# One column group in place of two in a line-by-line 2D convolution recurrence

## The chip, the cores and the metric

The kernel runs on one core of a Trainium2 chip. The metric is the device time of one execution in microseconds. "PE" is TensorE (the matrix engine, with its weight loads listed apart as "PEld"), "DVE" is VectorE, "ACT" ScalarE, "POOL" GpSimd.

## The reference

Four layers run on a map `x` of shape (4, 128, 56, 56): batch, channels, rows, columns. The change lies in layer 1, which adds to `x` four passes of a recurrence over the lines of its group-normalised map. Cut to what matters:

```
def _conv1d(x, w):
    return conv_general_dilated(x, w, window_strides=(1,), padding=((4, 4),))   # 9 taps, 128 -> 128 channels

def _propagate(x, w, axis, reverse):
    ...
    def step(prev, cur):
        new = cur + relu(_conv1d(prev, w))
        return (new, new)
    _, outs = scan(step, xm[0], xm[1:])
    ...

x = _propagate(x, w_down, 2, False)
x = _propagate(x, w_up, 2, True)
x = _propagate(x, w_right, 3, False)
x = _propagate(x, w_left, 3, True)
```

Each pass ("direction") takes 55 steps, one after the other: line i+1 becomes itself plus the relu of a 9-tap convolution of line i along the line. The lines are rows of the map in directions 0 and 1 and columns of the map in directions 2 and 3. The four batches don't depend on each other. All arithmetic is float32.

## The kernel before

The program is a sequence of stages. Each stage is a block with one instruction list per engine, with barriers between blocks, so that nothing of one stage overlaps another. Layer 0 (a selective scan) takes the first half of the span, layer 1 a tenth, layers 2 and 3 (attention and mixtures of experts on tokens) the rest.

In layer 1, `line_messages_layer` (L1769) keeps the whole map in SBUF as `maps`, [128 channels, 4 batches, 64, 64]: 56 by 56 values within a border of zeros 4 wide. A batch's map is 16 KiB in a partition. One step along a row is 4 bytes, one step down a column is 256 bytes. `scnn_stage` (L397) is called once for each direction.

`line(g, at, first)` is line number `at` of the two batches of group g, 56 values of each, beginning at position `first` of the padded line: 112 moving columns in two runs of 56. In directions 0 and 1 the values of a run lie side by side; in directions 2 and 3 they lie 256 bytes apart.

- PE (L421 to L428) runs a hardware loop over the 55 steps. In each, for group 0 and then group 1, it waits for that group's last update (`updated[g]`) and issues nine matmuls (L427), tap t with the 128x128 weights `wdir[:, t, :]` on the line moved by t, summed in PSUM bank g of `sums`. The addresses depend on the loop's register, so a small register instruction stands before each matmul. In the trace each float32 matmul has two weight loads and two matmul records: 36 records a step, 7920 in all four directions.
- DVE (L430 to L440) runs the same loop: for each group it waits for `convolved[g]` and then does line i+1 += max(sums, 0) in one instruction (L439, 112 elements a partition). Two small memsets of `mark` (L434) stand ahead of the loop and give the first `updated`.

So while DVE updates one group, PE convolves the other. The other engines have nothing in this stage but its barriers. The order of work here is set by the two loops as written; there is no planner.

Of the kernel before, what the change touches and what calls it, by code (L numbers as in the profile page):

```python
# [5 lines left out]
ALU = mybir.AluOpType  # L6
# [5 lines left out]
P = 128  # L12
HW = 56
# [15 lines left out]
B = 4  # L29
# [21 lines left out]
def opened(nc, ctx, stage):  # L51

    def sb(name, shape, dt=F32):
        return ctx.enter_context(nc.sbuf_tensor(f"{stage}_{name}", shape, dt))

    def ps(name, shape, dt=F32):
        return ctx.enter_context(nc.psum_tensor(f"{stage}_{name}", shape, dt))
    return sb, ps, Sems(nc, ctx, stage)
# [338 lines left out]
def scnn_stage(nc, y, wdir, direction):  # L397

    rows, reverse = direction < 2, direction % 2 == 1
    PAD = 4  # L400
    with ExitStack() as ctx:
        sb, ps, sem = opened(nc, ctx, f"sp{direction}")
        sums = ps("sums", [P, 2, 512])
        mark = sb("mark", [P, 2])
        convolved = [sem("convolved0"), sem("convolved1")]
        updated = [sem("updated0"), sem("updated1")]

        def line(g, at, first):
            pair = y[:, 2 * g:2 * g + 2, :, :]
            if rows:  # L410
                return pair[:, :, bass.ds(at, 1), first:first + HW].rearrange("p b r w -> p b (r w)")
            return pair.rearrange("p b r w -> p b w r")[:, :, bass.ds(at, 1), first:first + HW].rearrange("p b r w -> p b (r w)")

        def place(i, ahead):

            if reverse:
                return i * -1 + (PAD + HW - 1 - ahead)
            return i + (PAD + ahead)

        with nc.Block() as block:  # L420
            @block.tensor  # L421
            def _(pe):
                with pe.Fori(0, HW - 1) as i:
                    for g in range(2):
                        pe.wait_ge(updated[g], i + 1)
                        for t in range(9):
                            m = pe.matmul(sums[:, g, 0:2 * HW], wdir[:, t, :], line(g, place(i, 0), t), start=(t == 0), stop=(t == 8))  # L427
                        m.then_inc(convolved[g], 1)  # L428

            @block.vector  # L430
            def _(dve):
                for g in range(2):

                    dve.memset(mark[:, g:g + 1], 0.0).then_inc(updated[g], 1)  # L434
                with dve.Fori(0, HW - 1) as i:
                    for g in range(2):
                        cur = line(g, place(i, 1), PAD)
                        dve.wait_ge(convolved[g], i + 1)
                        dve.scalar_tensor_tensor(out=cur, in0=sums[:, g, 0:2 * HW].rearrange("p (b w) -> p b w", b=2), scalar=0.0,  # L439
                                                 in1=cur, op0=ALU.max, op1=ALU.add).then_inc(updated[g], 1)  # L440
        sem.clear()


# [1325 lines left out]
def line_messages_layer(nc, w, x1, x2, scnn_w):  # L1769

    with ExitStack() as ctx:
# [10 lines left out]
        for direction in range(4):  # L1782
            scnn_stage(nc, pad, wdir[:, direction, :, :], direction)
# [89 lines left out]
```

## Time and profile before

| | |
|---|---|
| median of 3 runs | 12889.56 us (12885.74 to 12897.25) |
| profiled execution, its own time | 12893.82 us |
| its span, first to last instruction | 12892.2 us |
| mean granted TensorE clock | 0.808 of full speed |
| PE busy | 9153.5 us (71%) |
| DVE busy | 9181.4 us (71%) |
| directions 0 to 3 of layer 1 | 6683.2 to 7897.9 us of the span |
| line 427 matmul records | 7920, 1209.1 us busy |
| line 439 updates | 440, 181.2 us busy |

Stages of the whole program have quite different limits, so the shares of the span say little about this one: the stretch from 6683 to 7898 us has to be read by itself. A record's duration on PE is from its start to its modelled end and overlaps with the next record; the pace of PE is the time between starts, which is a stretch divided by the records in it.

### The profile page before, as it was taken

To read this page: it belongs to the slowest core of one execution; us is meant where nothing else is said; L and a number is where in the kernel's file an instruction comes from. 1 tells how busy PE (TensorE), PEld (TensorE's weight loads), DVE (VectorE), ACT (ScalarE), POOL (GpSimd) and SP (SyncE) were. 2 spreads that over 40 slices of the span, in tenths; PEclk is the share of its full clock that TensorE was granted. 3 is DMA by queue.
4 is the path that set the end of the run, shared out by engine and by line. 5 is a ranking of instruction groups with operands and counts; after the bars stand their busy time and mean duration, and the time that the engine had idled before them with its cause. 6 is when DMAs were issued, how large, how long until landed. Compare 5 with 4: busy or idle time off the path is not lost. (4 is left out here: it accounts for less than half of the span.)

```text
span 12892.2 us, 112606 instructions
## 1 busy us (share of the span) xinstructions
PE 9153.5 (71%) x30176; PEld 5396.4 (42%) x30176; DVE 9181.4 (71%) x9297; ACT 5316.3 (41%) x8680; POOL 7014.2 (54%) x3984
## 2 busy tenths in 40 slices
PE   5766666676666766667769998989898984535345
PEld 2333333333323333233349997555555572212122
DVE  6999869999689996899951111546363626797878
ACT  3655535555355553555510002646464611121211
POOL 4999849999399993899920000010101006383754
PEclk6888868888688887788889998989898965656566
DMA  3444425444254442444410000000000030000000
GB/s 123 185 180 180 150 95 190 182 180 167 80 192 180 181 175 77 184 181 180 181 65 0 0 0 25 0 13 0 13 0 13 0 106 17 13 0 13 1 12 5
DMA packets 211018, 1140.91 MB, mean 88 GB/s; under 512 B 23673, under 2 KB 31809, under 8 KB 198186
## 3 DMA queue, kind: packets, MB, share of 16 engines
q1 hardware_dynamic: 210602, 1136.40, 23.8%
q8 instruction: 135, 2.21, 0.1%
q14 instruction: 281, 2.30, 0.1%
HBM read 998.23 MB, written 138.08 MB: 88 GB/s over the span
## 5 line engine op out<-in xcount | busy, mean ns | idle before, releaser
L834 PE MATMUL sc_ps_y<-sc_g,ident 128*128 128x512 f32 (+1 forms) x4096 | 1819.2, 572 | 1132.2 <-POOL sc_g L726 945.0
L828 PE MATMUL sc_ps_y<-sc_g,ident 128*128 128x512 f32 (+1 forms) x4096 | 1878.3, 588 | 575.2 <-POOL sc_g L720 322.7
L726 POOL TENSOR_TENSOR sc_g<-sc_h,sc_rows 128x784 f32<-128x784 f32 x1024 | 1894.0, 1850 | 113.0 <-DVE sc_h L815 94.7
L720 POOL TENSOR_TENSOR sc_g<-sc_h,sc_rows 128x784 f32<-128x784 f32 x1024 | 1902.6, 1858 | 38.4 <-DVE sc_h L801 29.8
L834 PEld LDWEIGHTS sc_ps_y<-sc_g,ident 128*128 128x128 f32 x4096 | 788.2, 208 | 2086.6 <-POOL sc_g L726 1271.8
L828 PEld LDWEIGHTS sc_ps_y<-sc_g,ident 128*128 128x128 f32 x4096 | 862.0, 224 | 1546.6 <-issue 843.6
L815 DVE TENSOR_TENSOR_SCAN sc_h<-sc_a,sc_state,sc_ps_b 128x784 f32<-128x784 f32 x768 | 1417.7, 1846 | 63.7 <-issue 3.6
L712 POOL TENSOR_TENSOR sc_dbu<-sc_pair,sc_rows 128x784 f32<-128x784 f32 x684 | 1273.4, 1862 | 72.3 <-DMA sc_rows<-scan_rows 72.3
L754 ACT COPY sc_ps_b<-sc_rows 128x784 f32<-128x784 f32 x1024 | 836.5, 817 | 953.2 <-DVE sc_h L815 948.8
L427 PE MATMUL sp_sums<-maps,w_scnn 128*128 x7920 | 1209.1, 322 | 8.6 <-DVE sp_mark L434 8.6
L427 PEld LDWEIGHTS sp_sums<-maps,w_scnn 128*128 128x128 f32 x7920 | 1208.1, 200 | 9.3 <-issue 9.3
L742 ACT ACTIVATE sc_ps_a<-sc_pair,w_A 128x784 f32<-128x784 f32 x684 | 627.9, 918 | 1010.0 <-DVE sc_h L801 870.8
L806 DVE TENSOR_TENSOR sc_ps_b<-sc_pair,sc_ps_b 128x784 f32<-128x784 f32 x1024 | 979.5, 957 | 0.0
L748 ACT ACTIVATE sc_a<-sc_pair,w_A 128x784 f32<-128x784 f32 x1024 | 955.3, 933 | 0.0
L801 DVE TENSOR_TENSOR_SCAN sc_h<-sc_ps_a,sc_state,sc_dbu 128x784 f32<-128x784 f32 x512 | 934.2, 1825 | 0.0
L439 DVE SCALAR_TENSOR_TENSOR maps<-sp_sums,maps 128x112 f32 x440 | 181.2, 412 | 1030.7 <-PE sp_sums L427 1030.7
L207 POOL TENSOR_TENSOR lna_diag<-ident,lna_rstd 112x448 f32<-112x448 f32 x28 | 25.9, 934 | 1569.2 <-DVE lna_rstd L231 1569.1
L1034 PE MATMUL rb_score<-xn_parts,rb_key 128*112 128x448 f32 x2352 | 729.9, 421 | 62.1 <-ACT rb_prob L1056 54.3
L1384 PE MATMUL ca_ps_t<-ident,ca_head_out 112*128 112x112 f32 x112 | 50.2, 449 | 955.4 <-DVE ca_head_out L1447 955.4
L1027 PE MATMUL rb_acc<-rb_prob,rb_val 112*128 112x448 f32 x1568 | 708.1, 541 | 0.0
L1086 DVE TENSOR_TENSOR rb_prob<-rb_prob,inv_row 112x448 f32<-112x448 f32 x784 | 490.0, 625 | 287.4 <-ACT rb_prob L1056 283.7
L1020 POOL COPY rb_val<-xt 112x128 f32 (+1 forms) x112 | 51.4, 459 | 1068.6 <-PE rb_acc L1027 1068.6
(297 smaller groups left out, 16604.2 us busy)
## 6 DMA issues: line engine op xcount, KB each, us to landing
sc_rows<-scan_rows SPq DMA_DIRECT2D x1024, 784.0 KB, 4.0
scan_steps<-pr_pair SPq DMA_DIRECT2D x128, 784.0 KB, 3.2
sc_pair<-scan_steps SPq DMA_DIRECT2D x64, 1568.0 KB, 7.8
ex_up<-in_w SPq DMA_DIRECT2D x16, 1024.0 KB, 5.0
ex_down<-in_w SPq DMA_DIRECT2D x16, 1024.0 KB, 5.3
xb<-in_x SPq DMA_DIRECT2D x8, 1568.0 KB, 6.7
scan_rows<-pr_xd SPq DMA_DIRECT2D x16, 392.0 KB, 5.7
x_after_layer<-so_res SPq DMA_DIRECT2D x28, 224.0 KB, 1.9
```

The source lines that it names most:

```text
L427: m = pe.matmul(sums[:, g, 0:2 * HW], wdir[:, t, :], line(g, place(i, 0), t), start=(t == 0), stop=(t == 8))
L712: pool.tensor_tensor(dbu[:, i % AHEAD, :], pair_at(s, 0, 1), rows[:, s % ROWS, 0, :], ALU.mult).then_inc(dbu0_ready, 1)
L720: pool.tensor_tensor(g[:, s % PRODS, 0, :], h[:, s % HIDDEN, 0, :], rows[:, s % ROWS, 1, :], ALU.mult).then_inc(g0_ready, 1)
L726: pool.tensor_tensor(g[:, s % PRODS, 1, :], h[:, s % HIDDEN, 1, :], rows[:, s % ROWS, 1, :], ALU.mult).then_inc(g1_ready, 1)
L748: act.activation(a[:, s % GROWN, :], pair_at(s, 1, 0), ACT.Exp, scale=w["A"][:, k, 1, n:n + 1]).then_inc(a1_ready, 1)
L754: act.copy(ps_b[:, 0:CH], rows[:, s % ROWS, 0, :]).then_inc(b_ready, 1)
L801: dve.tensor_tensor_scan(h[:, s % HIDDEN, 0, order], decay, input_, state[:, k, n, 0:1] if c else 0.0, ALU.mult, ALU.add).then_inc(h0_read ...
L806: dve.tensor_tensor(ps_b[:, 0:CH], pair_at(s, 1, 1), ps_b[:, 0:CH], ALU.mult).then_inc(dbu1_ready, 1)
L815: dve.tensor_tensor_scan(h[:, s % HIDDEN, 1, order], a[:, s % GROWN, order], ps_b[:, 0:CH][:, order], state[:, k, n, 1:2] if c else 0.0, A ...
L828: m = pe.matmul(ps_y[:, 0, lo:hi], w["ident"][:, :], g[:, s % PRODS, 0, lo:hi], start=(n == 0), stop=(n == NST - 1))
L834: m = pe.matmul(ps_y[:, 1, lo:hi], w["ident"][:, :], g[:, s % PRODS, 1, lo:hi], start=(n == 0), stop=(n == NST - 1))
L1034: m = pe.matmul(score[0:BT, 0:SUB], key[:, r, a, :], xn[:, b, cut(c)], start=(n == 0), stop=(n == 2))
```

## The change

The two groups become one. `line(at, first)` is now the line of all four batches, 224 moving columns in four runs of 56. A step is nine matmuls (L421 of the new kernel) of 224 columns and one update (L429) of 224 elements a partition, with one pair of semaphores. `sums` alternates between its two banks from step to step. The loops are written out by Python, so all addresses are constants, the register instructions and the loop branches are gone, and so are the memsets of `mark`; PE does not wait ahead of its first step.

```
-        mark = sb("mark", [P, 2])
-        convolved = [sem("convolved0"), sem("convolved1")]
-        updated = [sem("updated0"), sem("updated1")]
+        convolved, updated = sem("convolved"), sem("updated")
...
-                with pe.Fori(0, HW - 1) as i:
-                    for g in range(2):
-                        pe.wait_ge(updated[g], i + 1)
-                        for t in range(9):
-                            m = pe.matmul(sums[:, g, 0:2 * HW], wdir[:, t, :], line(g, place(i, 0), t), start=(t == 0), stop=(t == 8))
-                        m.then_inc(convolved[g], 1)
+                for i in range(HW - 1):
+                    if i:
+                        pe.wait_ge(updated, i)
+                    for t in range(9):
+                        m = pe.matmul(sums[:, i % 2, 0:B * HW], wdir[:, t, :], line(place(i), t), start=(t == 0), stop=(t == 8))
+                    m.then_inc(convolved, 1)
...
-                with dve.Fori(0, HW - 1) as i:
-                    for g in range(2):
-                        cur = line(g, place(i, 1), PAD)
-                        dve.wait_ge(convolved[g], i + 1)
-                        dve.scalar_tensor_tensor(out=cur, in0=sums[:, g, 0:2 * HW].rearrange("p (b w) -> p b w", b=2), scalar=0.0,
-                                                 in1=cur, op0=ALU.max, op1=ALU.add).then_inc(updated[g], 1)
+                for i in range(HW - 1):
+                    cur = line(place(i + 1), PAD)
+                    dve.wait_ge(convolved, i + 1)
+                    dve.scalar_tensor_tensor(out=cur, in0=sums[:, i % 2, 0:B * HW].rearrange("p (b w) -> p b w", b=B), scalar=0.0,
+                                             in1=cur, op0=ALU.max, op1=ALU.add).then_inc(updated, 1)
```

On PE, the loop of direction 0 in the kernel before, its first matmuls, the turn to the second group and its end ("ISA" is a register instruction; what stands in brackets is the semaphore that is waited for):

```order
L421 UNCONDITIONAL_BRANCH [waits barrier_Pool_Activation_PE_DVE_SP_release]
L423 UNCONDITIONAL_BRANCH
L423 ISA
L427 ISA [waits sp0_updated0]
L427 MATMUL sp_sums<-maps,w_scnn 128x112
...
L427 ISA [waits sp0_updated1]
L427 MATMUL sp_sums<-maps,w_scnn 128x112
...
L423 REGISTER_ALU
L423 COMPARE_AND_BRANCH
```

and the same place in the changed kernel:

```order
L92 UNCONDITIONAL_BRANCH
L415 UNCONDITIONAL_BRANCH [waits barrier_Pool_Activation_PE_DVE_SP_release]
L421 MATMUL sp_sums<-maps,w_scnn 128x224 x9
L421 MATMUL sp_sums<-maps,w_scnn 128x224 [waits sp0_updated]
L421 MATMUL sp_sums<-maps,w_scnn 128x224 x8
...
L414 UNCONDITIONAL_BRANCH
```

Eighteen matmuls of 112 columns between two waits on the same group became nine of 224 columns, and the work of the other group that stood between a group's last matmul and its next first one is gone: the first matmul of each step now waits for the update that follows the matmul just ahead of it.

On DVE, the loop of direction 0 before:

```order
L434 MEMSET sp_mark 128x1 x2
L435 UNCONDITIONAL_BRANCH
L435 ISA
L439 ISA [waits sp0_convolved0]
L439 SCALAR_TENSOR_TENSOR maps<-sp_sums,maps 128x2x56
L439 ISA [waits sp0_convolved1]
L439 SCALAR_TENSOR_TENSOR maps<-sp_sums,maps 128x2x56
```

and all of directions 0 and 1 in the changed kernel:

```order
L424 UNCONDITIONAL_BRANCH [waits barrier_Pool_Activation_PE_DVE_SP_release]
L429 SCALAR_TENSOR_TENSOR maps<-sp_sums,maps 128x4x56 [waits sp0_convolved] x55
L414 UNCONDITIONAL_BRANCH
L424 UNCONDITIONAL_BRANCH [waits barrier_Pool_Activation_PE_DVE_SP_release]
L429 SCALAR_TENSOR_TENSOR maps<-sp_sums,maps 128x4x56 [waits sp1_convolved] x55
```

Two updates of 2x56 elements a step became one of 4x56. Nothing outside `scnn_stage` is changed.

## Rows read from the trace of the kernel before

**Rows 1.** The page: span, busy shares, PE's granted clock in 40 slices

```profile
span 12892.2 us, 112606 instructions
...
PE 9153.5 (71%) x30176; PEld 5396.4 (42%) x30176; DVE 9181.4 (71%) x9297; ACT 5316.3 (41%) x8680; POOL 7014.2 (54%) x3984
...
PEclk6888868888688887788889998989898965656566
```

**Rows 2.** Windows by engine (PE, PEld, DVE, ACT, POOL, clock): directions 0 and 1, then 2 and 3

```profile
6683.00:7130.00 447.00, 444.23 (x3960) 443.88 (x3960) 60.51 (x222) 0.00 (x0) 0.00 (x0) 1.00 0.00 0
7130.00:7898.00 768.00, 764.86 (x3960) 764.17 (x3960) 120.93 (x224) 0.00 (x0) 0.00 (x0) 1.00 0.00 0
```

**Rows 3.** Waits of the tile `sp_sums` (us in total, times)

```profile
  PE sp_sums L427: 1030.7, 440
...
  DVE sp_mark L434: 8.6, 4
```

**Rows 4.** Windows of line 427 alone (PE, PEld, clock): inside directions 0 and 2

```profile
6700.00:6900.00 200.00, 200.00 (x1793) 200.00 (x1793) 1.00 0.00 0
7150.00:7350.00 200.00, 200.00 (x1038) 200.00 (x1037) 1.00 0.00 0
```

**Rows 5.** Line 427 inside direction 0, then inside direction 2 (ns min/median/max)

```profile
L427 PE MATMUL sp_sums<-maps,w_scnn x1793: 272/273/276, 6699.8 to 6899.9; 128*128 x200
...
L427 PE MATMUL sp_sums<-maps,w_scnn x1038: 367/370/371, 7149.7 to 7350.0; 128*128 x173
```

**Rows 6.** Lines of line 289, a convolution by nine matmuls in layer 0

```profile
L289 PE MATMUL cv_sums<-cv_pad,cv_diag x11: 538/538/539, 61.6 to 65.3; 128*128 128x448 f32 x11
L289 PEld LDWEIGHTS cv_sums<-cv_pad,cv_diag x10: 189/189/189, 61.9 to 65.3; 128*128 128x128 f32 x10
```

**Rows 7.** Timeline of PE in the scan: start us, us, instructions

```profile
420.13 1.48 PE L834 MATMUL sc_ps_y<-sc_g,ident 128*128 128x512 f32 x4
421.44 1.48 PE L828 MATMUL sc_ps_y<-sc_g,ident 128*128 128x512 f32 x4
```

**Rows 8.** Line 517, which reads its moving columns 224 bytes apart

```profile
L517 PE MATMUL pr_banks<-u,w_xproj x6: 901/902/903, 170.6 to 174.2; 128*128 128x392 f32 x6
```

**Rows 9.** Timeline of PE at the start of direction 1, then of direction 2

```profile
6907.74 4.49 PE L427 MATMUL sp_sums<-maps,w_scnn 128*128 x38 [1.64 <-DVE sp_mark L434]
...
7130.69 3.52 PE L427 MATMUL sp_sums<-maps,w_scnn 128*128 x17 [1.60 <-DVE sp_mark L434]
```

**Rows 10.** The update, line 439, inside direction 0, then inside direction 2

```profile
L439 DVE SCALAR_TENSOR_TENSOR maps<-sp_sums,maps x99: 273/275/275, 6701.2 to 6898.2; 128x112 f32 x99
...
L439 DVE SCALAR_TENSOR_TENSOR maps<-sp_sums,maps x57: 379/564/590, 7152.0 to 7346.6; 128x112 f32 x57
```

**Rows 11.** Timeline of the last update of direction 3

```profile
7897.52 0.38 DVE L439 SCALAR_TENSOR_TENSOR maps<-sp_sums,maps 128x112 f32 x1 [2.89 <-PE sp_sums L427]
```

**Rows 12.** Line 582: an update of the same kind, unit step, 784 elements

```profile
L582 DVE SCALAR_TENSOR_TENSOR pr_pair<-pr_banks,pr_soft x32: 973/975/976, 106.5 to 272.9; 128x784 f32<-128x784 f32 x32
```

**Rows 13.** Timeline of a group normalisation, with constant addresses

```profile
6677.86 0.59 PE L117 MATMUL gn_ps_mean<-gn_mv,group 128*128 128x1 f32 x2 [7.31 <-DVE gn_mv L100]
6678.49 0.16 DVE L102 COPY gn_mean<-gn_ps_mean 128x1 f32<-128x1 f32 x1 [0.68 <-PE gn_ps_mean L117]
...
6678.88 0.22 DVE L106 SCALAR_TENSOR_TENSOR gn_spread<-gn_dev,gn_mv 128x1 f32<-128x1 f32 x1
6679.15 0.50 PEld L119 LDWEIGHTS gn_ps_var<-gn_spread,group 128*128 128x128 f32 x2 [0.79 <-DVE gn_spread L106]
```

**Rows 14.** Windows by engine in the scan; PE's timeline between the first two

```profile
420.00:440.00 20.00, 13.24 (x36) 5.97 (x35) 19.57 (x15) 12.65 (x19) 20.00 (x12) 1.00 0.45 161
440.10:443.40 3.30, 3.30 (x7) 1.50 (x5) 3.30 (x3) 1.60 (x4) 3.30 (x3) 0.50 0.71 243
400.00:700.00 300.00, 208.79 (x482) 95.82 (x480) 294.44 (x210) 181.32 (x264) 294.11 (x163) 0.88 0.49 180
...
439.18 2.14 PE L834 MATMUL sc_ps_y<-sc_g,ident 128*128 128x512 f32 x4 [2.01 <-POOL sc_g L726]
```

More of the change, by code:

```diff
@@ L403, in scnn_stage, with line, place @@
         sums = ps("sums", [P, 2, 512])
-        mark = sb("mark", [P, 2])
-        convolved = [sem("convolved0"), sem("convolved1")]
-        updated = [sem("updated0"), sem("updated1")]
-        def line(g, at, first):
-            pair = y[:, 2 * g:2 * g + 2, :, :]
-            if rows:
[L411 to L418, printed above, removed]
+        convolved, updated = sem("convolved"), sem("updated")
+        def line(at, first):
+            if rows:
+                return y[:, :, at:at + 1, first:first + HW].rearrange("p b r w -> p b (r w)")
+            return y.rearrange("p b r w -> p b w r")[:, :, at:at + 1, first:first + HW].rearrange("p b r w -> p b (r w)")
+        def place(i):
+            return PAD + HW - 1 - i if reverse else PAD + i
         with nc.Block() as block:
@@ L422, in _ @@
             def _(pe):
-                with pe.Fori(0, HW - 1) as i:
-                    for g in range(2):
-                        pe.wait_ge(updated[g], i + 1)
-                        for t in range(9):
-                            m = pe.matmul(sums[:, g, 0:2 * HW], wdir[:, t, :], line(g, place(i, 0), t), start=(t == 0), stop=(t == 8))
-                        m.then_inc(convolved[g], 1)
+                for i in range(HW - 1):
[4 more added lines that the diff above has]
+                    m.then_inc(convolved, 1)
             @block.vector
             def _(dve):
-                for g in range(2):
-                    dve.memset(mark[:, g:g + 1], 0.0).then_inc(updated[g], 1)
-                with dve.Fori(0, HW - 1) as i:
-                    for g in range(2):
-                        cur = line(g, place(i, 1), PAD)
-                        dve.wait_ge(convolved[g], i + 1)
-                        dve.scalar_tensor_tensor(out=cur, in0=sums[:, g, 0:2 * HW].rearrange("p (b w) -> p b w", b=2), scalar=0.0,
-                                                 in1=cur, op0=ALU.max, op1=ALU.add).then_inc(updated[g], 1)
+                for i in range(HW - 1):
[3 more added lines that the diff above has]
+                                             in1=cur, op0=ALU.max, op1=ALU.add).then_inc(updated, 1)
         sem.clear()
```

## The prediction

> **What bounds the kernel now.** The page comes first: PE and DVE are each busy for 71% of the span [rows 1]. That is an average over stages with different limits, so the stage that is changed is read alone. The windows over its four directions show PE and its weight loads busy the whole time, DVE 14 to 16%, nothing else at all, and a granted clock of 1.00, which is 2.4 GHz [rows 2]. The waits agree: DVE waits 1030.7 us for the sums, PE only 8.6 us for DVE, in four waits at the starts of directions [rows 3]. So the stage goes at the pace of PE, and the update of one group is hidden under the convolution of the other. What is asked of the change is what a step's matmuls cost in the new form, and what it costs that nothing covers the update.
>
> The pace of PE is a stretch by its records: 200 us / 1793 = 0.1116 us in direction 0, 200 / 1038 = 0.1927 us in direction 2 [rows 4]. A step has 36 records: **4.016 us where lines are rows, 6.936 us where lines are columns**. The work is the same, the matmuls too; only the step between moving elements differs, 4 bytes or 256.
>
> **The matmuls, lines along rows.** A step has 18 records of 224 columns in place of 36 of 112. Is a record's 0.1116 us its columns or its weight load? Line 289 is the nearest row: also nine taps, 128x128 float32 weights loaded for each record, runs of 56 elements that start at any place in a padded line, full clock. Its 448 columns go at (65.3 - 61.6) / 10 = 0.37 us [rows 6]. In the scan, two records of 512 and two of 272 columns take 421.44 - 420.13 = 1.31 us [rows 7]: 0.835 ns a column. At that price 112 columns would need 0.094 us, less than 0.1116, so at 112 columns something else, the load, sets the pace, and the columns lie under it; at 448 the load lies under the columns. For 224 I take 224 x 0.835 ns + 2 ns = **0.189 us**, well inside these rows. The ends: 0.187, and 0.223 if the 0.1116 us were all columns. This is the change's gain: 18 x 0.189 = 3.40 us in place of 4.016.
>
> The Trainium skill, "TensorE: Matmul & The Clock Gate", Part 3, has a rule against this: a weight load overlaps a running matmul only where it goes to another row group, and here all 128 rows are used. Were load and columns one after the other, a record would take 0.112 + 0.189 = 0.301 us and the stage 18 x 0.112 x 220 = 444 us more than by my sum. Rows 6 speak against it, where loads of 0.189 us fit ten times into records 0.37 us apart; I weigh it as a rival with 0.01.
>
> **The matmuls, lines along columns.** Here 112 columns take 0.1927 us, which neither the load (0.1116) nor the array (0.094) explains: it is the reading of elements that lie far apart. Line 517 shows the same with 392 columns 224 bytes apart: (174.2 - 170.6) / 5 = 0.72 us a record, 1.84 ns a column [rows 8], against 1.72 here. So the price goes by columns, and doubling them doubles it: I take 2 x 0.1927 = **0.385 us**, as the pitch of 256 bytes stays. The ends: 0.38 if some 5 ns of a record are fixed, 0.412 at 1.84 ns a column. A step's 18 records take 6.94 us: **the larger matmul gains nothing here**.
>
> **The update, now uncovered.** It takes 0.275 us for 112 elements by rows [rows 10] and 0.975 us for 784 in line 582 [rows 12]: 1.04 ns an element over a fixed 0.158. For 224: **0.392 us**; ends 0.38 and 0.55 (twice the old one). By columns most take 0.564 us, a few 0.379 [rows 10], and the very last, with PE at rest, 0.38 [rows 11]. In the new kernel PE is always at rest then, so I start from 0.38: 0.222 over the fixed part, 1.98 ns an element, for 224 **0.602 us**; ends 0.50 (the added elements at the row price) and 1.13 (twice 0.564).
>
> **The hand-overs.** After the last matmul record starts, it must end. Its duration is 0.273 us at a pace of 0.112 and 0.370 at 0.193 [rows 5], and 0.538 at 0.376 for 448 columns [rows 6]: pace + 0.16 by rows, + 0.177 by columns, so 0.35 and 0.562 us now. From there to DVE takes 0.04 us (6677.86 + 0.59 to 6678.49), from DVE to the first weight load 0.05 (6678.88 + 0.22 to 6679.15) [rows 13], both with constant addresses as the changed kernel has them. The first record of a burst is longer, as nothing covers its load: 38 records took 4.49 us in direction 1, where 37 x 0.1116 + 0.273 = 4.40 are expected, so 0.09; 17 took 3.52 in direction 2, where 16 x 0.1927 + 0.370 = 3.45, so 0.07 [rows 9].
>
> **The sum of a step.** By rows: 0.05 + 0.09 + 17 x 0.189 + 0.35 + 0.04 + 0.392 = **4.135 us**, against 4.016: +0.119, and for 110 steps +13 us. By columns: 0.05 + 0.07 + 17 x 0.385 + 0.562 + 0.04 + 0.602 = **7.869 us**, against 6.936: +0.933, for 110 steps +103 us. The old kernel also had one uncovered start and one uncovered last update in each direction, outside its steps by my count, with the memsets and loop set-up: about 0.6 to 0.9 us each, so some 3 us come off. The register instructions and branches that go were on PE's and DVE's queues while PE ran without a gap, so their removal is worth nothing beyond the hand-over prices above. The written-out loops are 1980 matmuls of program to be fetched where 72 stood in loops, in a stage in which no data moves: nothing, unless PE shows gaps inside a burst.
>
> Total: +113 us against the profiled execution's own 12893.8: 13006.8. The median of the runs lies 4.3 us below that execution, so I forecast **13002 us**. The sensitivity: 1 ns on either record price is 18 x 110 = 2.0 us, 0.1 us on an update 11 us.
>
> **Rivals.**
>
> 1. *Faster, by the column directions.* If 0.1927 us were only in small part a price by columns, and the added 112 cost what they cost by rows (0.094), a record would take 0.287 us: a step 17 to 18 x 0.098 = 1.75 us less, 110 steps -193 us, in all 12810 us. For it: the trace has no record of 224 columns at this pitch, and 0.1927 us is one point, from which no slope can be read. Against it: rows 8, where 392 columns take 0.72 us. It decides the sign where a record costs under 0.385 - 113 / 1980 = 0.328 us. Chance 0.05.
> 2. *The clock falls.* PE would rest 0.05 + 0.04 + 0.392 = 0.48 us in each step by rows, 0.69 by columns, where it had no gap at all. At 1.2 GHz the row directions' records would take 0.373 us, 0.184 more, if the clock were low all the time: 18 x 0.184 x 110 = 364 us. By columns 0.385 us is above 0.373, so little is lost there. The scan shows what such rests do: PE was granted 1.00 for 20 us while busy 13.2 of them, and it fell to 0.50 right behind a rest of 2.01 us [rows 14]; over 300 us there the mean was 0.88, so the clock was low for 0.24 of the time. With that share: +88 us, 13090 us. The rests of the changed kernel are a quarter to a third as long as the one ahead of the fall. The Trainium skill, same page, "A second HAM failure mode", tells of a clock that goes up and down when PE idles shortly between groups of matmuls; by that it would be this case. Chance 0.06, nearly all below 13180.
> 3. *No difference.* A record price by columns of 0.32 to 0.34 us, between rival 1 and rows 8: 12890 us. Chance 0.02.
> 4. The serial load above: 13446 us, chance 0.01.
>
> That the change doesn't do what it says is excluded by the order of instructions: nine matmuls of 224 columns, each group of nine behind a wait for the update.
>
> **How the numbers follow.** The forecast has 0.86. Its own spread: the record by columns 0.38 to 0.412 gives -10 to +53 us, the record by rows at most +67 but likely within 5, the updates -11 to +17 by rows and -11 to +58 by columns, the hand-overs 0.05 us a step either way, 11 us. These don't all go one way; I take 12965 to 13085. To leave out no more than two in ten, with the nearer half of rival 2, the range is **12960 to 13100 us**. A difference of 0.2% (26 us) is about what a measurement of this kernel can tell from none. Faster by more: rival 1, 0.05. Within: 0.03. Slower: 0.86 + 0.06 less what falls within, so 0.92.
>
> **What would show it.** Windows inside the new directions: by rows 18 records a step of 4.13 us (0.189 apart within a burst), by columns 0.385 apart, step 7.87; a duration of the update of 0.39 and 0.60 us; waits of PE for DVE 216 times, 0.48 and 0.69 us each, where there were four; directions 0 and 1 some 455 us together, 2 and 3 some 866; granted clock 1.00. It is wrong if records by columns are clearly under 0.33 us apart, if PE's clock is below 1.00 in directions 0 and 1, or if a stage outside layer 1 has changed.

## The result, and the profile after

The changed kernel takes 12994.83 us (median of 4 runs, 12980.67 to 13011.77), the kernel before 12887.65 us (median of 4, 12879.27 to 12897.25): a ratio of 1.0084, 95% interval 1.0068 to 1.0100. It is slower by 107 us; the forecast was 13002 against 12889.6, slower by 112.

The page of the changed kernel; compare [rows 1]:

```profile
span 12996.9 us, 98722 instructions
...
PE 9130.4 (70%) x26216; PEld 5026.0 (39%) x26216; DVE 9109.9 (70%) x9069; ACT 5315.4 (41%) x8680; POOL 7015.8 (54%) x3984
...
PEclk6888868888688886888889887989898965656566
```

Windows by engine of the changed kernel: the program ahead of the four directions, the directions, and all behind them (PE, PEld, DVE, ACT, POOL, then the granted clock):

```profile
0.00:6682.00 6682.00, 4453.78 (x10248) 2076.60 (x10248) 5893.53 (x4452) 3496.91 (x4826) 5508.87 (x3032) 0.83 0.44 160
6682.00:8004.10 1322.10, 1187.26 (x3960) 844.19 (x3960) 112.12 (x220) 0.00 (x0) 0.00 (x0) 0.88 0.00 0
8004.10:12996.90 4992.80, 3489.38 (x12008) 2105.18 (x12008) 3104.28 (x4397) 1818.50 (x3854) 1506.89 (x952) 0.74 0.05 15
```

What lies ahead ends at 6682 us, in the kernel before at 6683; what lies behind takes 4992.8 us, before 12892.2 - 7898 = 4994.2. So what lies outside moved by 1 to 2 us, and the stage takes 1321.7 us from its first matmul to its last update in place of 1214.7: **+107.0 us, the whole difference** (the two profiled spans are 104.7 us apart, the medians 107.2). The same windows, directions 0 and 1 and then 2 and 3, answer to [rows 2]:

```profile
6682.40:7145.70 463.30, 409.01 (x1980) 365.56 (x1979) 43.10 (x110) 0.00 (x0) 0.00 (x0) 0.99 0.00 1
7146.10:8004.10 858.00, 777.95 (x1980) 478.27 (x1980) 69.03 (x110) 0.00 (x0) 0.00 (x0) 0.82 0.00 0
```

PE was busy for 99% of the stage and is now for 88% by rows and 91% by columns. The waits of the tile, against [rows 3] (the last line is PE's own wait):

```profile
L421 PEld LDWEIGHTS sp_sums<-maps,w_scnn x3960: 186/190/338, 6682.1 to 8002.2; 128*128 128x128 f32 x198
L421 PE MATMUL sp_sums<-maps,w_scnn x3960: 350/553/742, 6682.1 to 8002.6; 128*128 128x224 f32 x198
L429 DVE SCALAR_TENSOR_TENSOR maps<-sp_sums,maps x220: 391/508/629, 6688.6 to 8003.2; 128x224 f32<-128x224 f32 x110
...
  PE sp_sums L421: 1210.3, 220
  DVE maps L429: 375.6, 432
...
  PE sp_sums L421: 130.0, 216
```

DVE, which never was the bound, waits for PE as ever. New is that PE waits 130.0 us for the update, 216 times (54 steps in each of four directions); the larger number for the same waits, 245.6 us, is that of the weight loads, which end earlier than their matmuls. One step by rows (the second of direction 1) and one by columns (the second of direction 2), from the timeline: start us, us, engine, instructions, in brackets the idle time ahead:

```profile
6919.08 0.39 DVE L429 SCALAR_TENSOR_TENSOR maps<-sp_sums,maps 128x224 f32<-128x224 f32 x1 [4.41 <-PE sp_sums L421]
6919.52 3.35 PEld L421 LDWEIGHTS sp_sums<-maps,w_scnn 128*128 128x128 f32 x18 [0.83 <-DVE maps L429]
6919.52 3.69 PE L421 MATMUL sp_sums<-maps,w_scnn 128*128 128x224 f32 x18 [0.48 <-DVE maps L429]
6923.25 0.39 DVE L429 SCALAR_TENSOR_TENSOR maps<-sp_sums,maps 128x224 f32<-128x224 f32 x1 [3.79 <-PE sp_sums L421]
6923.70 1.44 PEld L421 LDWEIGHTS sp_sums<-maps,w_scnn 128*128 128x128 f32 x8 [0.83 <-DVE maps L429]
```

```profile
7153.16 0.63 DVE L429 SCALAR_TENSOR_TENSOR maps<-sp_sums,maps 128x224 f32<-128x224 f32 x1 [7.97 <-PE sp_sums L421]
...
7153.84 7.06 PE L421 MATMUL sp_sums<-maps,w_scnn 128*128 128x224 f32 x18 [0.72 <-DVE maps L429]
...
7160.94 0.63 DVE L429 SCALAR_TENSOR_TENSOR maps<-sp_sums,maps 128x224 f32<-128x224 f32 x1 [7.15 <-PE sp_sums L421]
...
7161.62 4.78 PE L421 MATMUL sp_sums<-maps,w_scnn 128*128 128x224 f32 x12 [0.72 <-DVE maps L429]
```

A step by rows goes from 6919.52 to 6923.70: 4.18 us, of which PE's burst of 18 records is 3.69 and its rest 0.48. By columns it goes from 7153.84 to 7161.62: 7.78 us, a burst of 7.06 and a rest of 0.72. Against 4.016 and 6.936 us before [rows 4]. The durations, inside direction 1 and inside direction 2, answer to [rows 5, 10]:

```profile
L421 PE MATMUL sp_sums<-maps,w_scnn x863: 350/352/457, 6929.7 to 7130.0; 128*128 128x224 f32 x173
```

```profile
L421 PE MATMUL sp_sums<-maps,w_scnn x463: 553/557/637, 7149.5 to 7349.8; 128*128 128x224 f32 x155
```

The pace follows from a burst: a first record is about 0.10 us longer by rows, so (3.69 - 0.352 - 0.10) / 17 = 0.190 us; (7.06 - 0.557 - 0.07) / 17 = **0.378 us** by columns, where two old records took 0.385.

The granted clock is 0.99 in directions 0 and 1, but **0.82 in directions 2 and 3**, where it had been 1.00. It alternates there between 0.50 and 1.00. Two stretches within bursts of direction 2, one at each level (line 421 alone: PE, PEld, clock), hold the same number of records:

```profile
7162.20:7165.50 3.30, 3.30 (x11) 2.63 (x10) 0.50 0.00 0
7170.00:7173.30 3.30, 3.30 (x11) 1.74 (x10) 1.00 0.00 0
```

Over the whole of direction 2 the records start 0.379 us apart at either level, so the lower clock costs these matmuls nothing.

### The profile page after: what moved, and what is told of

Same layout as the page of the kernel before. It is cut to its first block and busy times, and to the rows that moved or that the text cites. A ratio compares the mean times of both kernels' runs of the same rounds, so it can differ in the third digit from the quotient of the medians.

```text
span 12996.9 us, 98722 instructions
## 1 busy us (share of the span) xinstructions
PE 9130.4 (70%) x26216; PEld 5026.0 (39%) x26216; DVE 9109.9 (70%) x9069; ACT 5315.4 (41%) x8680; POOL 7015.8 (54%) x3984
## 5 line engine op out<-in xcount | busy, mean ns | idle before, releaser
L421 PE MATMUL sp_sums<-maps,w_scnn 128*128 128x224 f32 x3960 | 1187.3, 460 | 136.9 <-DVE maps L429 130.0
L421 PEld LDWEIGHTS sp_sums<-maps,w_scnn 128*128 128x128 f32 x3960 | 844.2, 218 | 479.3 <-DVE maps L429 245.6
L429 DVE SCALAR_TENSOR_TENSOR maps<-sp_sums,maps 128x224 f32<-128x224 f32 x220 | 112.1, 510 | 1210.3 <-PE sp_sums L421 1210.3
```

What stands on the lines that cost most here:

```text
L421: m = pe.matmul(sums[:, i % 2, 0:B * HW], wdir[:, t, :], line(place(i), t), start=(t == 0), stop=(t == 8))
```

## The experiments

The lengths of "the four directions" below run from the first matmul to the last update of the stage. Where two kernels have the same direction, its length repeats within 2 us (two groups by rows: direction 0 takes 223.3 to 224.8 us in five traces, direction 1 221.6 to 223.4), whereas whole runs of one kernel scatter by 16 to 31 us. So a kernel that was run once is read by the stage.

### Written-out loops alone

Two groups as before, loops in Python, constant addresses, no `mark`:

```
-                with pe.Fori(0, HW - 1) as i:
+                for i in range(HW - 1):
                     for g in range(2):
-                        pe.wait_ge(updated[g], i + 1)
+                        if i:
+                            pe.wait_ge(updated[g], i)
...
-                with dve.Fori(0, HW - 1) as i:
+                for i in range(HW - 1):
```

> Two groups of 112 columns as before, but with written-out loops and constant addresses. My theory: in the kernel before PE never waits for the loops, so the four directions take what they took, 1214.7 us within 2 us, and the whole 12888 us within 10. Rival (the written-out loops are part of the loss, by the fetching of a longer program): gaps appear inside bursts of PE, the directions take 20 us or more longer. Rival (they are a gain that hides part of the loss): the directions take 10 us or more less.

Measured: the four directions take 1214.3 us (before: 1214.7), the whole 12892.6 against 12889.5 for the kernel before. Its waits, as [rows 3]:

```profile
  PE sp_sums L427: 1033.1, 440
...
  PEq L44: 6.7, 4
```

PE waits for no update. Neither rival holds: while PE has no gap, the loops are free, and so is the longer program. None of the loss comes from writing the loops out.

### One group, in loops

`pair = y`, one `g`, 224 columns, everything else as before:

```
-            pair = y[:, 2 * g:2 * g + 2, :, :]
+            pair = y
...
-                    for g in range(2):
+                    for g in range(1):
...
-                            m = pe.matmul(sums[:, g, 0:2 * HW], wdir[:, t, :], line(g, place(i, 0), t), start=(t == 0), stop=(t == 8))
+                            m = pe.matmul(sums[:, g, 0:B * HW], wdir[:, t, :], line(g, place(i, 0), t), start=(t == 0), stop=(t == 8))
```

> One group of 224 columns, but in hardware loops with register addresses. My theory: the register instructions stand now on the path between PE's last matmul and DVE, and between DVE and PE's first: 0.15 us in place of 0.04 and about 0.15 to 0.2 in place of 0.05, so 0.2 to 0.25 us more in each of 220 steps than in the changed kernel: directions 1366 to 1377 us, whole 13040 to 13050. Rival (the register instructions still run ahead of the waits, as they did with two groups): within 5 us of the changed kernel's 1321.7.

Measured: directions 1370.3 us, inside the 1366 to 1377 of my theory; the whole 13066.4, 16 us above its range. (24 us more than in the changed kernel lie behind the stage and 5 less ahead of it, where the two kernels are the same; I don't know their cause.) The timeline of a step by rows:

```profile
6988.96 3.69 PE L427 MATMUL sp_sums<-maps,w_scnn 128*128 x18 [0.73 <-DVE maps L439]
6992.84 0.39 DVE L439 SCALAR_TENSOR_TENSOR maps<-sp_sums,maps 128x224 f32 x1 [4.04 <-PE sp_sums L427]
...
6993.39 3.69 PE L427 MATMUL sp_sums<-maps,w_scnn 128*128 x18 [0.74 <-DVE maps L439]
```

and the windows of its directions 0 and 1, then 2 and 3:

```profile
6677.10:7165.50 488.40, 407.53 (x1980) 364.85 (x1980) 42.80 (x112) 0.00 (x0) 0.00 (x0) 1.00 0.00 0
7167.00:8047.50 880.50, 777.90 (x1980) 478.74 (x1980) 68.66 (x111) 0.00 (x0) 0.00 (x0) 0.82 0.00 0
```

The burst is the 3.69 us of the changed kernel; DVE begins 0.19 us after it in place of 0.04, and PE 0.16 after DVE in place of 0.05: a step of 4.43 us. So the written-out loops of the change are what keeps its loss small: with the grouping, the register instructions that carry the waits are on the path, and removing them is worth 1370.3 - 1321.7 = 48.6 us. (The changed kernel also alternates between two PSUM banks, which this one doesn't. No run has the two apart, but both wait for the update in each step whatever the bank.) The two halves of the change are +155.6 us for the grouping alone, and -48.6 for the loops once the grouping is there, 0 without it.

### No dependency

```
-                    if i:
-                        pe.wait_ge(updated, i)
+                    if i > 1:
+                        pe.wait_ge(updated, i - 1)
...
-                        m = pe.matmul(sums[:, i % 2, 0:B * HW], wdir[:, t, :], line(place(i), t), start=(t == 0), stop=(t == 8))
+                        m = pe.matmul(sums[:, i % 2, 0:B * HW], wdir[:, t, :], line(place(0), t), start=(t == 0), stop=(t == 8))
```

> The changed kernel, but every step convolves the first line, so that PE has no need to wait for the update just ahead (it waits for the one before that, for its PSUM bank). It leaves out the recurrence. My theory: the whole exposed part goes and the pace of records stays: steps of 18 x 0.1895 = 3.41 us by rows and 18 x 0.3785 = 6.81 us by columns, directions about 1128 us, whole about 12800. Rival (records of 224 columns in a long row run slower than in bursts, or the update disturbs PE's reads): directions above 1150 us.

Measured: directions 1136.6 us, under the 1150 of the rival, whole 12816.6; windows of directions 0 and 1 and of 2 and 3:

```profile
6680.40:7061.00 380.60, 379.22 (x1980) 373.95 (x1980) 42.67 (x109) 0.00 (x0) 0.00 (x0) 0.99 0.00 1
7063.00:7817.00 754.00, 752.25 (x1980) 410.17 (x1978) 71.65 (x110) 0.00 (x0) 0.00 (x0) 1.00 0.00 0
```

1980 records in 380.6 us and in 754.0 us: 0.192 and 0.381 us apart, 1 to 2 ns more than I put in, which is the 8 us between 1136.6 and 1128. The exposed part of the changed kernel is thus 1321.7 - 1136.6 = 185.1 us (462.4 - 380.2 = 82.2 by rows, 857.0 - 754.1 = 102.9 by columns), and what the larger matmul saves without it is 1214.7 - 1136.6 = 78.1 us: 445.1 - 380.2 = 64.9 by rows and 765.9 - 754.1 = 11.8 by columns. **78 us gained, 185 us given back.** And at a granted clock of 1.00 the column records are no faster than the changed kernel's at 0.82.

The update by columns shows something else. PE reads line 0 all along here, and the updates of lines 1, 2 and 3 take longer than all others:

```profile
L429 DVE SCALAR_TENSOR_TENSOR maps<-sp_sums,maps x3: 1060/1061/1061, 7069.5 to 7083.2; 128x224 f32<-128x224 f32 x3
...
L429 DVE SCALAR_TENSOR_TENSOR maps<-sp_sums,maps x51: 625/630/632, 7090.0 to 7432.0; 128x224 f32<-128x224 f32 x51
```

The others take 0.63 us beside PE's reads, as the changed kernel's updates do with PE at rest. Lines 0 to 3 lie in the same four floats of each row of the map, the first of which stands at position 4. The next experiment comes back to this.

### Another row pitch

```
-        pad = ctx.enter_context(nc.sbuf_tensor("maps", [P, B, 64, 64], F32))
+        pad = ctx.enter_context(nc.sbuf_tensor("maps", [P, B, 64, 68], F32))
```

> The kernel before with a row pitch of 68 elements (272 bytes) in the maps in place of 64 (256 bytes). Theory A (the price of a column read is that each element lies in another short piece of memory, whatever the pitch): directions 2 and 3 keep 0.193 us a record, 382.5 us each. Theory B (it is a conflict of the pitch of 256 bytes, a power of two): records fall towards 0.112 us, directions 2 and 3 towards 222 us each, whole about 12570. Theory C (a pitch that is no power of two is dearer, as the 1.84 ns a column of line 517 at 224 bytes would have it): 0.206 us a record, 408 us each, whole about 12940.

Measured: directions 2 and 3 take 398.0 us each, the whole 12924.5 against 12889.5. Line 427 inside direction 2, and the update there:

```profile
7150.00:7350.00 200.00, 200.00 (x999) 200.00 (x999) 1.00 0.00 0
```

```profile
L439 DVE SCALAR_TENSOR_TENSOR maps<-sp_sums,maps x56: 354/356/359, 7151.5 to 7350.0; 128x112 f32 x56
```

A record takes 200 / 999 = 0.200 us. None of the three is met in its number. Theory B falls: it is no conflict of the power of two. The price is there at each distance tried, and differs a little: 1.72 ns a column at 256 bytes, 1.79 at 272, 1.84 at 224 [rows 8]. Rows 8 alone don't show that last price: the granted clock there was 0.55, and at half clock even this line's records with unit step are 0.653 us apart, 1.67 ns a column. But at full clock the records with 224 bytes between elements still start 0.721 us apart and those with unit step 0.329. These are the first and the second of the following rows; from 194.4 us on and all through the second the granted clock is 1.00:

```profile
L517 PE MATMUL pr_banks<-u,w_xproj x3: 901/902/902, 193.6 to 195.1; 128*128 128x392 f32 x3
...
L517 PE MATMUL pr_banks<-u,w_xproj x5: 492/492/493, 95.9 to 97.2; 128*128 128x392 f32 x5
```

What does go with 272 bytes is the slow update: 0.356 us in each case, where at 256 bytes most took 0.564 beside PE's reads [rows 10]. And at 256 bytes not all are slow: every eighth update of directions 2 and 3 takes 0.38 us, though PE reads beside it as ever. It is the one update in eight whose line enters a new group of four floats while PE still reads the other group's line before it. With the three slow updates of the missing dependency this points to the four floats as the cause: by this reading DVE is held up where both engines are in the same four floats of rows 256 bytes apart, and not merely by PE's reading. No run tries it by itself. Under PE's pace that was worth nothing.

### Columns laid side by side

Between directions 1 and 2 the maps are copied, transposed, into a second set; `scnn_stage` treats all four directions as rows; the last addition reads the copy transposed.

```
+        turned = ctx.enter_context(nc.sbuf_tensor("turned", [P, B, 64, 64], F32))
...
+            def turn(eng, copy, b):
+                copy(turned[:, b, 4:60, 4:60], pad[:, b, 4:60, 4:60].rearrange("p r w -> p w r"))
...
+        for direction in range(2, 4):
+            scnn_stage(nc, turned, wdir[:, direction, :, :], direction)
...
-                        dve.tensor_tensor(v, v, pad[:, b, 4:60, 4:60], ALU.add).then_inc(added, 1)
+                        dve.tensor_tensor(v, v, turned[:, b, 4:60, 4:60].rearrange("p w r -> p r w"), ALU.add).then_inc(added, 1)
```

DVE copies two batches, ScalarE and GpSimd one each; GpSimd sets the second maps to zero beside DVE's memset of the first.

> The kernel before, but between directions 1 and 2 the maps are copied into a second, transposed set of maps, so that columns lie side by side too; the last addition reads them back transposed. My theory (the 0.193 us a record of directions 2 and 3 are the price of moving elements 256 bytes apart): directions 2 and 3 take 222 us each in place of 383, which is 322 us less; the copy costs 10 to 20 us, the slower last addition some 10: whole 12585 to 12610. Rival (the price has to do with what directions 2 and 3 are otherwise, weights or place in memory): no gain there, whole 12910 to 12925.

Measured: 12605.4 us (median of 4, 12584.7 to 12607.2) against 12888.3 (median of 7): a ratio of 0.9776, 95% interval 0.9760 to 0.9793, inside the range of my theory. The windows of directions 0 and 1, then 2 and 3, and the timeline of the copy:

```profile
6680.60:7128.70 448.10, 445.75 (x3960) 445.41 (x3960) 60.37 (x223) 0.00 (x0) 0.00 (x0) 0.99 0.00 0
7143.20:7590.10 446.90, 445.14 (x3960) 444.79 (x3960) 60.25 (x221) 0.00 (x0) 0.00 (x0) 0.99 0.00 0
```

```profile
7129.83 7.26 ACT L1791 COPY turned<-maps 128x3136 f32<-128x3136 f32 x1 [451.86 <-PEq L44]
7129.84 7.25 POOL L1791 COPY turned<-maps 128x3136 f32<-128x3136 f32 x1 [489.57 <-SPq L1789]
7129.85 12.65 DVE L1791 COPY turned<-maps 128x3136 f32<-128x3136 f32 x2 [0.84 <-PEq L44]
```

All four directions now take the same, some 446 us for two. The copy takes 12.65 us; with the barriers around it 14.2 us pass between the last update of direction 1 and the first matmul of direction 2, where there had been 1.2. The last addition takes 21.7 us in place of 13.4. So the price of the column directions is the distance of the elements in memory, not their weights or their place. (DVE's update has unit step too now, but it was hidden in both kernels, and the slow records had the same pace between the updates as beside them.) This is the version that beats both kernels.

The same with one group of 224 columns:

> The same transposed copy, but with one group of 224 columns as in the changed kernel. My theory: all four directions now take what direction 1 takes in the changed kernel, 229.8 us, so 8 us each more than with two groups: about 30 us above e5_turned_pairs, whole 12615 to 12640. Rival (with unit steps everywhere the larger matmul wins): at or below e5_turned_pairs.

Measured: 12625.7 us (median of 4, 12617.1 to 12633.4), a ratio of 0.9794 to the kernel before (0.9777 to 0.9810), 20 us above the two groups. The intervals of the two ratios overlap, so the whole doesn't tell them apart. The stage does: from first matmul to last update 939.1 us against 909.2, +29.9. Windows as above:

```profile
6681.70:7143.90 462.20, 408.37 (x1980) 365.12 (x1980) 42.68 (x109) 0.00 (x0) 0.00 (x0) 1.00 0.00 1
7157.80:7620.90 463.10, 409.26 (x1980) 365.84 (x1980) 42.78 (x111) 0.00 (x0) 0.00 (x0) 0.99 0.00 1
```

So also where every read has unit step, one group loses, by 7 to 8 us a direction.

### An uneven split

The first experiment's kernel with a group of three batches and one of one:

```
+        NB = (3, 1)
...
-            pair = y[:, 2 * g:2 * g + 2, :, :]
+            pair = y[:, 3 * g:3 * g + NB[g], :, :]
```

> Written-out loops with an uneven split: a group of three batches (168 columns) and one of one batch (56 columns), each covering the other's update. My theory (a record costs the larger of its load, 0.112 us, and its columns, 0.835 ns each by rows and 1.66 ns each over 7 ns by columns): records of 0.142 and 0.112 us by rows, 0.286 and 0.112 by columns; steps of 4.57 and 7.16 us; directions 251 us and 394 us each, 1294 in all. The cover holds: PE waits for no update. Rival (the load is only partly hidden and adds to the columns): records of 168 columns by rows above 0.16 us. Rival (the uncovered update is what matters, whatever the records): the directions take no longer than with two even groups, 1214 us.

Measured: directions 1297.7 us (expected 1294), whole 12977.1. The waits show the cover whole:

```profile
L428 PE MATMUL sp_sums<-maps,w_scnn x7920: 212/303/620, 6682.5 to 7979.7; 128*128 128x168 f32 x110, 128*128 128x56 f32 x88
...
  PE sp_sums L428: 1125.9, 440
...
  PEq L44: 6.5, 4
```

and a step by rows lasts 6996.66 - 6992.07 = 4.59 us (expected 4.57):

```profile
6992.07 0.33 DVE L437 SCALAR_TENSOR_TENSOR maps<-sp_sums,maps 128x168 f32<-128x168 f32 x1 [2.42 <-PE sp_sums L428]
...
6996.66 0.33 DVE L437 SCALAR_TENSOR_TENSOR maps<-sp_sums,maps 128x168 f32<-128x168 f32 x1 [2.42 <-PE sp_sums L428]
```

Nothing is exposed, and yet the stage is 83 us slower than with two even groups, since the group of 56 columns pays 0.112 us a record for its loads. This is the other half of the theory by itself: a record costs its load or its columns, whichever is longer, and the two don't add. By rows I estimate that they are equal at some 134 columns (0.112 us / 0.835 ns); no run lies there. 168 columns with the load added would have been 0.25 us, a step 18 x 0.112 = 2.0 us longer.

### More work for DVE

```
+                    dve.scalar_tensor_tensor(out=spare[:, :, :], in0=sums[:, i % 2, 0:B * HW].rearrange("p (b w) -> p b w", b=B), scalar=0.0,
+                                             in1=cur, op0=ALU.max, op1=ALU.add)
                     dve.scalar_tensor_tensor(out=cur, in0=sums[:, i % 2, 0:B * HW].rearrange("p (b w) -> p b w", b=B), scalar=0.0,
```

> The changed kernel with one more instruction of the update's size per step, into a spare tile, ahead of the update. My theory (whatever DVE does in a step lies bare): each step grows by the instruction's own 0.39 us by rows and 0.63 us by columns, 110 x 1.02 = 112 us: directions about 1434 us, whole about 13105. PE's rest in a step is then about 0.88 us by rows and 1.35 by columns. Rival (the clock falls in the row directions as it already does in the column directions): up to 0.184 us more on each of 18 records for as long as it is low, 364 us if always: directions 1480 us and above, with a granted clock below 1.00 in directions 0 and 1. By columns a low clock costs nothing in either theory, records stay 0.38 us apart.

Measured: directions 1401.9 us, +80.2 where 112 were expected, and the whole 13076.5 in one run where 13105 was. The timeline of a step by rows shows why:

```profile
6991.30 0.39 DVE L430 SCALAR_TENSOR_TENSOR sp_spare<-sp_sums,maps 128x224 f32<-128x224 f32 x1 [3.79 <-PE sp_sums L422]
6991.60 0.38 DVE L432 SCALAR_TENSOR_TENSOR maps<-sp_sums,maps 128x224 f32<-128x224 f32 x1
...
6992.04 3.69 PE L422 MATMUL sp_sums<-maps,w_scnn 128*128 128x224 f32 x18 [0.78 <-DVE maps L432]
```

The second instruction starts 0.30 us after the first, which lasts 0.39: two on DVE in a row overlap at their ends. What the instruction adds to DVE's work, 0.30 us by rows and, from the directions' lengths (452.9 against 428.5 us), 0.44 by columns, it adds to the step: 55 x (0.295 + 0.444) x 2 = 81 us. The theory holds; its price for two instructions in a row was too high. Windows:

```profile
6680.50:7175.10 494.60, 408.22 (x1980) 365.13 (x1980) 75.31 (x220) 0.00 (x0) 0.00 (x0) 1.00 0.00 1
7175.80:8082.40 906.60, 779.05 (x1980) 486.69 (x1980) 116.47 (x220) 0.00 (x0) 0.00 (x0) 0.81 0.00 0
```

By rows the clock stays at full speed with PE resting 0.78 us in each step of 4.47, so a rest longer than the changed kernel's 0.48 did not bring it down. By columns it was 0.81 with rests of 1.15 us, against 0.82 with 0.72.

### Another way to share the copy

The transposed version with DVE copying three batches, ScalarE one, GpSimd none:

> As e5_turned_pairs, but DVE copies three batches and ScalarE one, GpSimd none. In e5 DVE took 9.9 us for its first copy while GpSimd and ScalarE copied and 2.8 us for its second, alone. Theory A (DVE and GpSimd hold each other up): three copies on DVE take 3 x 2.8 = 8.4 us, the copy stage 8 to 9 us in place of 12.65, whole 4 us below e5_turned_pairs. Theory B (ScalarE holds DVE up as well): DVE's first copies last as long as ScalarE's does, the stage takes 12 us or more, no gain.

Measured: the copy takes 9.90 us in place of 12.65, whole 12593.4 us in one run, inside the scatter of the other. DVE's copies lasted 3.68 and 3.56 us beside ScalarE's and 2.84 alone; with GpSimd also at work the first had lasted 9.92. So both theories hold in part. Beside ScalarE DVE takes a quarter more. The 9.92 us are GpSimd's 7.25 and then 2.67, about what a copy takes alone: as if DVE had waited until GpSimd was done. No run has GpSimd beside DVE without ScalarE.

Not tried: covering a part of the update by doing the first and last taps in two halves and the middle ones in one piece. Both halves would have to lie in one PSUM bank, and DVE would read it while PE writes to it.

## Why the prediction was right

The sign, the place and the size held (+107 us measured, +113 in the sum), and one statement, that the clock would stay at 1.00, did not. By its steps:

- **What bounds the stage.** PE's pace, with the update hidden. Shown: with written-out loops nothing moves, and with the uneven split PE's waits are as before; and PE's four waits for DVE became 216 when the second group was gone.
- **The record by rows.** 0.189 us predicted, 0.190 measured. The reading of the nearest rows, line 289 and the scan, as "the larger of load and columns" is shown at 56, 168 and 224 columns. The rule of the Trainium skill ("TensorE: Matmul & The Clock Gate", Part 3) that a load overlaps only with a matmul of another row group does not hold in this kernel: 0.301 us would have been measured. The same Part of the Trainium skill also lets a load be pulled ahead where it goes to a background weight buffer; the runs fit that, and don't show the mechanism.
- **The record by columns.** 0.385 predicted, 0.378 measured: this term was mis-sized. 112 columns take 0.1927, 224 take 0.378, so 1.66 ns a column over 7 ns that are fixed, 2 ns under the lower end of 0.38 that the text named. 110 steps x 18 x 0.007 = 14 us too much in the sum. That the larger matmul gains next to nothing there is shown (11.8 us of 766). One support was weaker than it looked: rows 8 were read as the price at full clock, and were at 0.55. The same line at full clock bears them out.
- **The uncovered update.** 0.392 predicted and measured by rows; 0.602 predicted, 0.628 measured by columns, 3 us. (Its range by rows was given as -11 to +17 us; from ends of 0.38 and 0.55 it is -1 to +17. The forecast doesn't use it.) Shown by the missing dependency (185 us less) and by the doubled update.
- **The hand-overs.** The rest of PE is 0.48 us by rows as predicted, 0.72 by columns (0.69). The burst by rows is 3.69 us where 3.65 were added up: 4 us in all. Direction 0 took 232.6 us, direction 1 229.8, the difference at its start, where the clock is not yet up (0.86 granted from 6683 to 6700 us).
- **The sum.** By rows 110 x (4.18 - 4.016) = +18 us (predicted +13), by columns 110 x (7.78 - 6.936) = +93 (predicted +103), and the rest of the 107, -4, at the ends of the directions (predicted -3). The errors of +5 and -10 us have opposite signs: that the total came within 6 us is in part luck.
- **Rival 1** (a record by columns under 0.328 us) falls by the measured 0.378, and the transposed maps show that the distance of the elements is the cause of that price.
- **Rival 2, the clock**, came half true, and the text's "granted clock 1.00" was wrong for directions 2 and 3: there it was 0.82. It cost nothing, since records there start 0.379 us apart at 0.50 and at 1.00, as the rival's "little is lost there" had it for columns. What the Trainium skill says in "TensorE: Matmul & The Clock Gate", "A second HAM failure mode", of a clock that goes up and down when PE idles between groups agrees with directions 2 and 3. It does not with 0 and 1, where PE rests 0.48 us in each step and the clock stays up, and the loss of throughput that it tells of is not there. My argument against the rival, that PE's rests were much shorter than those ahead of a fall in the scan, was not sound: by columns the clock fell with rests of 0.72 us, by rows it stayed up with 0.73 (one group in loops, 1.00 in its windows) and 0.78 (doubled update). What went with the fall is not the rest's length alone, but rests together with records at half the pace of those by rows; with records as slow and no rests (the kernel before, the missing dependency) it stayed at 1.00. Why the clock falls for the one and not the other is open.

## What to carry to other kernels

Before two independent chains are merged to have larger matmuls, add up both sides for one step: what the records save (here 64.9 / 110 = 0.59 us by rows and 11.8 / 110 = 0.11 by columns, as the missing dependency shows) and what the second chain had hidden, which is the drain of the last matmul, the update and both hand-overs (here 82.2 / 110 = 0.75 us and 102.9 / 110 = 0.94). A saving on register instructions is worth nothing while the engine runs without a gap and becomes worth 0.22 us a step as soon as they stand on the path. And where PE's pace is far from both its loads and its columns, look at how its moving operand lies in memory before anything else: one transposed copy of the map, 12.7 us (14.2 with its barriers), and an addition that is 8 us slower brought 2.2% where the grouping lost 0.8%.

## What the runs showed of the hardware

- TensorE reads float32 moving elements that lie 224 to 272 bytes apart at 1.7 to 1.84 ns a column, against 0.835 ns for unit step. The granted clock makes no difference to it at 256 bytes (0.379 us for 224 columns at 0.50 and at 1.00) nor at 224 (0.721 us for 392). The Trainium skill's "SBUF — State Buffer", in its note on cachelines, says that a step of more than 4 float32 elements is paid for; the trace agrees at the steps that were run, 56, 64 and 68 elements, and adds the price.
- The update of 112 elements by columns at 256 bytes takes 0.564 us beside PE's reads in seven cases of eight and 0.38 in the eighth, as with PE at rest; at 272 bytes it takes 0.356 beside them. The slow ones are those whose line lies in the same four floats of the rows, 256 bytes apart, as the line that PE reads; 224 elements take 1.06 us there and 0.63 elsewhere. PE's pace shows no trace of it: its records stay 0.193 us apart.
- DVE's strided copy of 3136 elements took 2.8 us alone, 3.6 beside ScalarE's and 9.9 beside ScalarE's and GpSimd's, of which 7.25 are GpSimd's own.
- A second DVE instruction in a row starts 0.09 us before the end of the first as recorded.
